# Routed expert results weighed and added to token rows in memory, instead of stored and gathered

**Trace summary.** One profiled execution on the slowest core, in us unless ns is written; L12 is line 12 of the kernel. 1 busy time (PEld: TensorE's weight loads), 2 busy tenths in 40 slices (PEclk: granted clock), 3 DMA queues, 4 the chain that ended last, 5 costly groups with the idle time before them and its releaser, 6 DMA issues. The chain is left out here.

```text
span 2573.6 us, 39245 instructions
## 1 busy us (share of the span) xinstructions
PE 2161.8 (84%) x14181; PEld 1312.3 (51%) x14181; DVE 1409.6 (55%) x2291; ACT 1698.5 (66%) x2057; POOL 432.3 (17%) x553
## 2 busy tenths in 40 slices
PE   5995999999999999999767558999999999996000
PEld 4772333333333333333255346888888888885000
DVE  4662222222222222222178666888888888885767
ACT  4664999999999999999646434555555555552000
POOL 1111000000000000000023256660000000001765
PEclk9997999999999999999889778999999999998555
DMA  5876655555545555553146355664444445442666
GB/s 188 295 278 148 103 88 86 88 87 87 89 85 87 87 87 87 86 86 76 35 161 217 119 185 196 241 234 170 182 163 173 167 163 185 160 168 97 194 202 205
DMA packets 207224, 375.49 MB, mean 146 GB/s; under 512 B 18680, under 2 KB 141688, under 8 KB 197752
## 3 DMA queue, kind: packets, MB, share of 16 engines
q1 hardware_dynamic: 161616, 301.10, 43.5%
q0 software_dynamic: 15632, 43.01, 5.6%
q10 hardware_dynamic: 29856, 29.76, 3.5%
HBM read 230.01 MB, written 143.65 MB: 145 GB/s over the span
## 5 line engine op out<-in xcount | busy, mean ns | idle before, releaser
L937 ACT ACTIVATE att_prob<-att_scores 128x1024 f32<-128x1024 f32 (+2 forms) x1152 | 1022.5, 1047 | 42.6 <-PE att_scores L889 35.6
L908 PE MATMUL att_out<-att_prob,att_va 128*32 128x512 f32 (+3 forms) x5120 | 591.7, 543 | 14.7 <-DVE att_prob L969 14.7
L889 PE MATMUL att_scores<-att_qs,att_ks 50*128 50x512 f32 (+3 forms) x2560 | 470.0, 433 | 21.9 <-DMA att_qs<-guard 20.3
L969 DVE SCALAR_TENSOR_TENSOR att_prob<-att_prob,att_tri 128x512 f32<-128x512 f32 x224 | 144.7, 687 | 614.4 <-ACT att_prob L937 614.3
L889 PEld LDWEIGHTS att_scores<-att_qs,att_ks 50*128 50x128 f32 x2560 | 213.2, 185 | 504.5 <-ACT att_prob L937 429.5
L1518 PE MATMUL moe_ps<-moe_xt_hi,moe_w_hi 128*128 128x512 f32 x896 | 357.6, 399 | 11.6 <-ACT moe_h L1584 8.1
L1518 PE MATMUL moe_ps<-moe_xt_lo,moe_w_hi 128*128 128x512 f32 x896 | 351.8, 393 | 0.0
L1518 PE MATMUL moe_ps<-moe_xt_hi,moe_w_lo 128*128 128x512 f32 x896 | 351.6, 392 | 0.0
L1713 POOL DMA_INDIRECT comb_yy<-rows_out,keep_slot x128 | 131.6, 1028 | 692.8 <-PEq L1704 635.1
L1584 ACT ACTIVATE moe_h<-moe_ps,moe_wb 128x512 f32<-128x512 f32 x224 | 151.6, 677 | 117.3 <-PE moe_ps L1518 90.7
L835 POOL DMA_DIRECT2D ctx_scr<-att_cout x64 | 48.2, 753 | 1002.3 <-DVE att_cout L987 961.9
(11 more groups left out here) (194 smaller groups left out, 2965.6 us busy)
## 6 DMA issues: line engine op xcount, KB each, us to landing
moe_wraw<-w_experts SPq DMA_DIRECT2D x56, 1412.0 KB
qk_parts<-proj_qk SPq DMA_DIRECT2D x64, 512.0 KB, 4.0
moe_xin<-rows_in SPq DMA_DIRECT2D x56, 512.0 KB
rows_out<-moe_y ACTq DMA_DIRECT2D x56, 512.0 KB
att_qs<-qk_parts SPq DMA_DIRECT2D x180, 128.0 KB
att_ks<-qk_parts SPq DMA_DIRECT2D x180, 128.0 KB
rows_in<-att_zeros SPq DMA_DIRECT2D x16, 1280.0 KB, 20.5
proj_xin<-x SPq DMA_DIRECT2D x16, 512.0 KB
```

The costliest lines, as they stand in the source:

```text
L889: last = nc.tensor.matmul(pss[e % SBUFS][:, h, at:at + CH - q0], ks[s][rows, half, kt * P:(kt + 1) * P], qs[s][rows, half, c * CH + q0:(c ...
L908: last = nc.tensor.matmul(pso[k % 2][strip, q0:], va[team % 2][:, kt, strip], prob[u % PBUFS][:, h, at:at + CH - q0], start=(kt == 0), sto ...
L937: nc.scalar.activation(prob[u % PBUFS][:, half * 2:half * 2 + 2, start:], pss[e % SBUFS][:, :, start:], ACT.Exp, scale=HD ** -0.5)\
L969: V.scalar_tensor_tensor(block, block, GREATEST, bcast(mask[:], 1, [P, TEAM, w]), op0=ALU.min, op1=ALU.mult).then_inc(masked, 1)
```

**Old kernel.**

| what | us |
| --- | --- |
| time, median of 3 runs (2556.97 to 2571.64) | 2564.82 |
| the profiled execution: its own time | 2575.32 |
| the profiled execution: its span in the trace | 2573.6 |
| busy in the span: TensorE (PE) | 2161.8 |
| busy in the span: ScalarE (ACT) | 1698.5 |
| busy in the span: VectorE (DVE) | 1409.6 |
| busy in the span: GpSimd (POOL) | 432.3 |

**Task.**

```python
x = x + layernorm(attention(layernorm(x)))
t = layernorm(x).reshape(8192, 256)
scores = softmax(t @ gate_w.T)                 # 8 experts
idx = top_k(scores + gate_b, 2)
weights = scores[idx]
for each expert e:                             # and the shared expert, with weight 1
    g, l = split((t @ w1.T + b1) * (t @ w3.T + b3))   # even, odd columns
    a = min(g, 7) * sigmoid(1.702 * min(g, 7)) * (clip(l, -7, 7) + 1)
    y = a @ w2.T + b2
ffn = sum over the 2 chosen experts of weight * y + shared y
x = x + layernorm(ffn)
```

**Change tried.** There are 39 routed chunks in place of 40 (the most that 8 experts can need). `rows_in` holds only sorted rows, each of 258 floats: the row, its token number and its weight. GpSimd copies the number and weight behind each token's row before the scatter; since a token has two weights, each shared chunk is loaded twice (`xin`, `twin`). Padding rows carry the numbers of 512 spare rows behind the sums. The shared result is stored to `sums`. A routed chunk's result is multiplied by its rows' weights on ScalarE and added to `sums` in memory by four indirect DMAs with an add, after the chunk before has landed its own. The combine stage reads one sum per token; normalization moves from VectorE to ScalarE, loads run up to four chunks ahead, and GpSimd issues the stores. The experts and combine stages are written out in full, without hardware loops.

```diff
-ROUTED = 2 * T // CH + E
+ROUTED = 2 * T // CH + E - 1
+TAIL = 2
+RW = D + TAIL
...
 def experts(...)
+                    for r, rows in enumerate((xin[s], twin[s])):
+                        nc.gpsimd.tensor_copy(rows[:, :, D:], tails[:, r, c * TPC:(c + 1) * TPC, :])
+                    pool.wait_ge(tailed, 2 * c + 2)
...
-                                in_=xin[s][:, j, :], in_offset=None).then_inc(scattered[s], 16)
+                                in_=rows[:, j, :], in_offset=None).then_inc(scattered[s], 16)
+                def read_tails(c):
...
+                    nc.gpsimd.tensor_copy(wgt[k % TAILS][:], xin[s][:, :, D + 1]).then_inc(wgt_done, 1)
+                    nc.gpsimd.tensor_copy(token[k % TAILS][:], xin[s][:, :, D]).then_inc(token_done, 1)
+                def add(c):
...
+                    pool.wait_ge(y_weighed[s], (n - HALF + 1) * TPC)
+                    for m, d in (divmod(c - 1, 2), divmod(c - 2, 2)):
+                        wait_kept(pool, m + 1, d)
+                    pool.wait_ge(token_done, k + 1)
+                    for j in range(TPC):
+                        pool.indirect_dma_start(
+                            out=sums, out_offset=bass.IndirectOffsetOnAxis(token[k % TAILS][:, j:j + 1], 0),
+                            in_=y[s][:, j, :], in_offset=None, compute_op=ALU.add).then_inc(added[s], 16)
...
+                    if c < NCH:
+                        sp.dma_start(xin[s][:, :, 0:D], tok_ch[c]).then_inc(x_loaded[s], 16)
+                        sp.dma_start(twin[s][:, :, 0:D], tok_ch[c]).then_inc(twin_loaded[s], 16)
+                    else:
...
+                        sp.dma_start(xin[s][:], rin_ch[c - NCH]).then_inc(x_loaded[s], 16)
...
                 def store(n, s):
                     act.wait_ge(y_biased[s], n * 2 + 2)
-                    act.dma_start(rout_ch[chunk_of(n, s)].rearrange("a p j d -> p (a j) d"), y[s][:])\
-                        .then_inc(y_stored[s], 16)
+                    if c < NCH:
+                        act.dma_start(sum_ch[c], y[s][:]).then_inc(y_stored[s], 16)
+                        return
+                    act.wait_ge(wgt_done, c - NCH + 1)
+                    for j in range(TPC):
+                        nc.scalar.activation(y[s][:, j], y[s][:, j], ACT.Copy,
+                                             scale=wgt[(c - NCH) % TAILS][:, j:j + 1]).then_inc(y_weighed[s], 1)
...
-                in_pairs(act, NEC, step)
+                in_turn(NEC, step)
...
 def combine(...)
+        IN, OUT = 4, 2
...
+                    sp.dma_start(acc[c % IN][:], sum_ch[c]).then_inc(loaded[c % IN], 16)
...
+                    sp.dma_start(x1[c % IN][:], x1_scr[c]).then_inc(x1_loaded[c % IN], 16)
...
-                            pool.indirect_dma_start(
-                                out=yy[s][:, r, j, :], out_offset=None, in_=rows_out,
-                                in_offset=bass.IndirectOffsetOnAxis(slot[:, r, t:t + 1], 0))\
-                                .then_inc(gathered[s], 16)
...
+                    pool.dma_start(out_ch[c], res[c % OUT][:]).then_inc(stored[c % OUT], 16)
...
+                        nc.scalar.activation(nrm[c % OUT][:, j], acc[c % IN][:, j], ACT.Identity,
+                                             bias=shift[c % 2][:, j:j + 1], scale=rstd[c % 2][:, j:j + 1])\
+                            .then_inc(normed, 1)
...
-                        V.scalar_tensor_tensor(acc[s][:, j], yy[s][:, 0, j], wgt[s][:, 0, j:j + 1], sh[s][:, j],
-                                               ALU.mult, ALU.add).then_inc(first[s], 1)
...
+                measure(0)
+                for c in range(NCH):
+                    invert(c)
+                    if c + 1 < NCH:
+                        measure(c + 1)
+                    if c:
+                        finish(c - 1)
+                finish(NCH - 1)
```

More of the change, by code:

```diff
@@ L61 @@
 AX_X = mybir.AxisListType.X
-assert NEC % 2 == 0 and ROUTED * CH % (P * B * TEAMS) == 0
+assert (2 * T + E * (CH - 1)) // CH <= ROUTED
 class Phase:
@@ L129, in in_rounds, with in_turn @@
         round_(it)
+def in_turn(count, step):
+    for c in range(count):
+        step(*divmod(c, 2), divmod(c + 1, 2) if c + 1 < count else None, divmod(c - 1, 2) if c else None)
 def chunk_of(n, s):
@@ L149, in build @@
     x1_scr = dram("x1_scr", (NCH, P, TPC, D))
-    rows_in = dram("rows_in", (ROWS, D))
-    rows_out = dram("rows_out", (ROWS, D))
+    tokens = dram("tokens", (T, D))
+    sums = dram("sums", (T + CH, D))
+    rows_in = dram("rows_in", (ROUTED * CH, RW))
     x_ch = x.rearrange("b (c j p) d -> (b c) p j d", j=TPC, p=P)
@@ L169, in build @@
         logits = keep.sb("logits", [E, T])
-        weight = keep.sb("weight", [P, 2, NT])
+        tails = keep.sb("tails", [P, 2, NT, TAIL])
         slot = keep.sb("slot", [P, 2, NT], I32)
@@ L175, in build @@
         project(nc, ident, power, minus_one, heads_of, norms, wqkv, x_ch, qk_parts, v_scr)
[L176 to L180, removed]
+        attend(nc, ident, norms, qk_parts, v_scr, guard, ctx_ch, rows_in, sums)
+        attention_out(nc, ident, power, minus_one, wo, gw, b_o, x_ch, ctx_ch, x1_scr, tok_ch, logits)
+        route(nc, ident, gate_b, logits, tails, slot, expert_of)
+        experts(nc, ident, tok_ch, rows_in, rin_ch, sum_ch, sums, w_experts, tails, slot, expert_of)
+        combine(nc, sum_ch, x1_scr, out_ch)
 def prepare(nc, ident, power, minus_one, heads_of, wqkv, wo, gw, w_attn, w_gate, guard):
@@ L780, in attend @@
         pre = ph.sb("pre", [P, 2 * P])
-        ZR = ROUTED * CH // P // ALL_TEAMS
-        zeros = ph.sb("zeros", [P, ZR * D])
+        ZR = 12
+        FILLS = ROUTED * CH // (P * ZR)
+        assert FILLS * P * ZR == ROUTED * CH and FILLS < ALL_TEAMS and P * ZR % CH == 0
+        zeros = ph.sb("zeros", [P, ZR, RW])
+        spare = ph.sb("spare", [P, ZR], I32)
         z_made, z_stored = ph.sem("zeros_made"), ph.sem("zero_rows_stored")
@@ L860, in _ @@
                     if team == 1:
[L861 to L864, removed]
+                        sp.wait_ge(z_made, 5)
+                        sp.dma_start(sums[T:, :].rearrange("(p r) d -> p r d", p=P), zeros[:, 0:TPC, 0:D])\
+                            .then_inc(z_stored, 16)
+                    if team <= FILLS:
+                        sp.dma_start(sorted_rows[team - 1], zeros[:].rearrange("p r d -> p (r d)"))\
+                            .then_inc(z_stored, 16)
+                sp.wait_ge(z_stored, 16 * (1 + FILLS))
             def loads_by(team):
@@ L994, in _ @@
                 clear(1)
+                dve.wait_ge(z_made, 2)
+                V.tensor_scalar(spare[:], spare[:], CH - 1, None, ALU.bitwise_and).then_inc(z_made, 1)
+                dve.wait_ge(z_made, 3)
+                V.tensor_copy(zeros[:, :, D], spare[:]).then_inc(z_made, 1)
+                dve.wait_ge(z_made, 4)
+                V.tensor_scalar(zeros[:, :, D], zeros[:, :, D], float(T), None, ALU.add).then_inc(z_made, 1)
                 for u in range(ALL_UNITS + FINISH):
@@ L1267, in _, with route @@
                 in_steps(dve, NCH, step)
-def route(nc, ident, gate_b, logits, weight, slot, expert_of):
+def route(nc, ident, gate_b, logits, tails, slot, expert_of):
     with ExitStack() as ctx:
@@ L1326, in _ @@
                                allow_small_or_imprecise_dtypes=True).then_inc(made, 1)
+                nc.gpsimd.iota(tails[:, :, :, 0], pattern=[[0, 2], [P, NT]], base=0, channel_multiplier=1,
+                               allow_small_or_imprecise_dtypes=True).then_inc(made, 1)
                 pool.wait_ge(zeroed, 1)
@@ L1384, in _ @@
                     then(V.tensor_tensor(tmp[:, r], hot[:, r], score[:], ALU.mult))
-                then(V.tensor_reduce(weight[:], tmp[:], AX_X, ALU.add))
+                then(V.tensor_reduce(tails[:, :, :, 1], tmp[:], AX_X, ALU.add))
                 dve.wait_ge(counted, 2)
@@ L1416, with experts @@
 BOTH_STEP = 18
-def experts(nc, ident, rin_ch, rows_in, rout_ch, w_scr, slot, expert_of):
+def experts(nc, ident, tok_ch, rows_in, rin_ch, sum_ch, sums, w_experts, tails, slot, expert_of):
     with ExitStack() as ctx:
@@ L1434, in experts @@
         wb = ph.sb2("wb", [P, 2 * FB + D])
+        TAILS = 3
+        twin = ph.sb2("twin", [P, TPC, RW])
+        wgt = [ph.sb(f"wgt{i}", [P, TPC]) for i in range(TAILS)]
+        token = [ph.sb(f"token{i}", [P, TPC], I32) for i in range(TAILS)]
         psT = ph.ps("psT", [P, KT, CH])
@@ L1447, in experts, with wait_kept @@
         y_done, y_biased, y_stored = ph.sem2("y_product"), ph.sem2("y_biased"), ph.sem2("y_stored")
-        scattered = ph.sem2("tokens_scattered")
+        scattered, added = ph.sem2("tokens_scattered"), ph.sem2("results_added")
+        y_weighed, tailed, twin_loaded = ph.sem2("y_weighed"), ph.sem("tails_added"), ph.sem2("twin_loaded")
+        wgt_done, token_done = ph.sem("weights_ready"), ph.sem("tokens_ready")
+        HALF = NCH // 2
+        def wait_kept(eng, n, s):
+            if n <= HALF:
```

(177 more changed lines are left out.)

48 lines of the change are left out of this document (21 added, 27 removed).

**Estimate beforehand.** It took TensorE to bound the experts stage, and VectorE and the DMA engines, waiting for each other, the combine stage. From 2564.8 us it took 15 and 87, added 10 and 5: 2478 us, between 2445 and 2540.

**After the run.** Change in run time: -3.0%.

The changed kernel takes 2490.39 us (median), the kernel before 2565.94 us in the same comparison: a ratio of 0.9701, 95% interval 0.9683 to 0.972, so it is 3% faster, by 75.5 us. The profiled executions have spans of 2492.8 and 2573.6 us, 80.8 us apart.

| stretch of the profiled execution | before, us | after, us | difference |
| --- | --- | --- | --- |
| start to the combine stage's first load | 2367.1 | 2413.3 | +46.2 |
| combine stage | 206.5 | 79.5 | -127.0 |
| span | 2573.6 | 2492.8 | -80.8 |

The account below looks back on a forecast made before the run.

Parts of the forecast that it names:

- The forecast of the combine stage: Combine stage: 6.8 us a chunk with loads four chunks ahead, 119 us in place of about 206, 87 us saved.
- VectorE's statistics and residual: Combine stage, per chunk: VectorE keeps statistics of 4 x 0.41 us and a residual of 1.23 us.
- its small operations: Combine stage: VectorE's small operations, with statistics and residual, make about 6 us a chunk.
- The transfers: Combine stage: a chunk moves 1.57 MB in place of 2.62 MB, 6 to 7.5 us at 210 to 260 GB/s.
- The adds stay off the path: Experts stage: four issues at 0.95 us and a landing fit within a chunk's 14.93 us; only the last chunk is exposed.
- The way to a slower time that the forecast named: Experts stage: adds landing in 20 us cost 39 chunks 5 us each, about 2670 us; chance of slower 0.19.
- One chunk less: Experts stage: one routed chunk fewer removes 14.93 us.
- The exposed end: End of the experts stage: only the last chunk's weighing and add are exposed, 10 us.
- The double loads in the shared chunks: Shared chunks: the double loads and the tails may cost 5 us.

**Why the time came near the forecast, by two errors that nearly cancel.**

The time was forecast at 2478 us, between 2445 and 2540, and measured at 2490.4 us. That it came within 12 us is luck: the gain in the combine stage was forecast 40 us too small, and a loss of 68.5 us in the experts stage was put at nothing.

**The main cause of the gain is the combine stage: it fell from 206.5 to 79.5 us because, of two lists of work of some 10 us a chunk each, one left it and the other was cut to 4.2 us.** In the kernel before, VectorE's operations of one chunk followed each other in 9.79 us, and GpSimd's eight gathers took as long to issue (8 x 1.25 us, with the pauses between). Taking away the gathers alone left a chunk at 9.65 us and the stage at 163.7 us (2530.3 us in all): VectorE's chain stood alone. Putting eight gathers a chunk back into the changed stage made a chunk 10.9 us and the stage 189.5 us (2604.9 us): GpSimd's issues stood alone. Only with both changed does a steady chunk take 4.17 us (3.95 us on average over the stage), and VectorE's shorter chain then fills it. The gathers' own 42.8 us lay mainly at the start and end of the stage and in two chunks of 20.8 and 23.9 us, broken runs in which VectorE's small operations stalled (in the first they began 1.40 us apart, in place of 0.20) while GpSimd issued every 1.25 us. How much of VectorE's part is due to the weighed adds, to the normalization that moved to ScalarE, to the new order of the operations or to the loop written out was not tried apart; by the timeline before, the two weighed adds took 3.3 us and the scaling 1.5 us of the 9.79.

**The forecast of the combine stage was right in kind and too small: 87 us forecast, 127 us measured.** It took 6.8 us a chunk, from about 6 us of VectorE and 6 to 7.5 us of transfers, and the chunk takes 3.95 us on average. Both terms were mis-sized. VectorE's statistics and residual were put at 2.87 us and take 2.63 us; its small operations were left with about 3.1 us, for which no row was read, and take 1.5 us. The transfers were put at 210 to 260 GB/s, from a stage in which the DMA engines waited for others; with loads four chunks ahead they ran at 359 GB/s, busy throughout. The Trainium skill ("Perfetto Trace Analysis", section "Roofline") gives about 435 GB/s as the bound of a core's 16 DMA engines; the 359 GB/s at a busy share of 1.01 agree in kind and lie 17% below it. The forecast had also seen that VectorE and the DMA engines were both unsaturated on average; in the steady chunks VectorE was nearly saturated (busy 22.14 of 25 us from 2425 to 2450 us, with one operation behind the other), and the average was lowered by the interruptions.

**"The adds stay off the path" is the step that failed.** The forecast compared four issues at 0.95 us and a landing with the 14.93 us of a chunk, and expected no loss but the last chunk's. The adds themselves do stay off the path, but GpSimd's copies of the next chunk's tails (each row's token number and weight) stand behind them in the same queue, and the load of rows two chunks on waits for these copies. An issue with an add took 2.03 us, not 0.95, so the copies came late, the rows landed after TensorE wanted them (41.2 us in 19 waits from 1800 to 2380 us), and 11 of the 19 waits were followed by a slower clock. The cost is 68.5 us: with the copies given to VectorE (and six buffers for them in place of three) and the adds left alone, the span fell from 2492.8 to 2424.3 us, and the kernel took 2426.5 us, a ratio of 0.9429 to the kernel before in place of 0.9701. With the add left out of the transfers, and the copies and their three buffers as they were, it took 2423.7 us. So the loss came from the order of one queue together with the length of the issues; the load on the DMA engines is excluded as the cause, since the version with the copies on VectorE has them busier (0.68 against 0.62). The Trainium skill ("DMA: Bandwidth & Descriptors", section "SWDGE vs HWDGE vs iDMA") says that a transfer that accumulates can be issued from GpSimd alone; in this case's traces all 156 adds are GpSimd's.

**The way to a slower time that the forecast named did not come about.** It was that one chunk's adds would not have landed before the next chunk's were due. In the changed kernel's timeline the four issues of a chunk begin within 8.5 us (2008.57 to 2017.05 us) and one lands 4.3 us (median) after its issue, so 12.8 us of a chunk's 16.4. From 1800 to 2380 us GpSimd's adds waited 35 times for ScalarE's weighing, and never for a landing that the trace shows.

**The small terms.** One chunk less is worth 14.7 us, as forecast (14.93 us, an average that held a start-up). The exposed end was put at 10 us: from the last result of VectorE to the first load of the combine stage it takes 16.9 us in place of 4.9, so 12 us. The double loads in the shared chunks were put at 5 us and cost nothing: TensorE is busy 90.00 of 90 us from 1560 to 1650 us, where it was busy 78.40 before. The kernel before lost about as much in its other version too: without the gathers it was busy 118.92 of the 130 us from 1520 to 1650 us (118.40 with them), and the changed kernel and its three variants were busy all 130. So these 11 us belong to the change, but which part of it gives them was not tried. Together, -14.7 - 127.0 + 12 - 11.6 + 68.5 = -72.8 us; the other 8 of the 80.8 us between the profiled spans are not put down to any term.

**What to carry to other kernels.**

When work moves to an idle engine, look at what stands behind it in that engine's queue: a copy of a few floats that frees a buffer may gate a load two stages on, and it belongs on an engine that comes to it early. When a stage's engines are all half busy on average, read the period of its steady part: two lists of equal length run side by side, and removing one alone left the steady chunk at 9.65 of 9.79 us here, with a third of the gain. Size a queue of issues by the very kind of issue: one that does more in the transfer may hold its engine longer.

**What the hardware showed beyond what was expected.**

- An indirect DMA of 128 rows of 1 KB with an add holds GpSimd 2.03 us (median; 1.55 us for the last chunk's four, when no products ran), without one 0.96 us. The queue's time in the DMA engines, from 1900 to 2300 us, was 27.7% of 16 engines for 97 issues with an add and 10.3% for 110 without: 0.277 x 16 x 400/97 = 18.3 against 0.103 x 16 x 400/110 = 6.0 us of engine time an issue, three times as much.
- A wait of TensorE can cost more than itself. Windows of the changed kernel around a wait of 2.39 us for a chunk's rows, which ended at 2023.52 us; the columns are the stretch, its length, the busy time and number of instructions of PE, PEld, DVE, ACT and POOL, the granted clock, the DMA share and GB/s:

```profile
2018.00:2021.00 3.00, 3.00 (x16) 2.28 (x14) 2.87 (x4) 1.55 (x4) 1.20 (x3) 1.00 0.69 87
2021.00:2024.00 3.00, 0.61 (x5) 0.48 (x5) 2.62 (x4) 1.93 (x5) 0.61 (x1) 1.00 0.91 299
2024.00:2026.00 2.00, 2.00 (x11) 1.67 (x10) 1.48 (x3) 1.06 (x1) 1.70 (x2) 0.68 0.92 339
2026.00:2028.00 2.00, 2.00 (x6) 1.58 (x5) 0.40 (x1) 0.69 (x1) 1.82 (x1) 0.50 0.93 224
2028.00:2034.00 6.00, 6.00 (x27) 4.90 (x26) 4.07 (x4) 3.41 (x3) 4.68 (x4) 0.99 0.60 74
```

The granted clock is full while TensorE works, and after the 2.39 us of idle time it is at the lower of its two levels (1.2 of 2.4 GHz) until about 2028 us: six matmuls in 2 us where 27 in 6 us follow. After 11 of the 19 waits for rows from 1800 to 2380 us the clock fell like this; after the other eight it stayed full, although six of these were as long (2.2 to 2.5 us). From 1800 to 2300 us the trace has 2413 matmuls, against 2743 in the version with the copies on VectorE: 12% fewer, or some 60 us of work, of which TensorE idled 37 us. That the other 23 us are the clock's is an estimate from these counts.
- A copy of 128 x 4 floats took GpSimd a median of 1.03 us behind the adds, by its rows, which begin while the last add still runs (2018.02 us in one chunk, the add until 2018.61 us); on VectorE the same copy took a median of 0.37 us.
